# Two attentions, a ternary FFN and sixteen experts on one core: expert events by a table, masks on TensorE, the first attention in a finer order

## Chip, cores and metric

One core of one Trainium2 chip runs the whole program in one launch. The metric is the device time in microseconds of an execution; the kernel before took 1105.02 us as the median of 3 runs (1101.45 to 1107.82).

## What is computed

Four sequences of 512 tokens and 256 features pass through two layers. Cut to what matters:

```python
x = x + attention16(layernorm(x))      # 16 heads of 16, causal: mask = triu(neg, k=1)
x = x + ternary_ffn(layernorm(x))      # weights quantised to -s, 0, s; silu(up) * gate, 1024 wide
x = x + attention1(layernorm(x))       # one head of 256, biases, no mask
x = x + experts(layernorm(x))
# attention16
att = einsum('bhtd,bhsd->bhts', q, k) / sqrt(16) + mask
z = einsum('bhts,bhsd->bhtd', softmax(att), v);  return z @ Wo.T
# experts: 16 routed ones of width 176, weights of the best 4 by sigmoid(logits) + gate_b, and a shared one
h3 = silu((x @ w1) * (x @ w3));  routed = sum_e router_probs[e] * (h3 @ w2[e])
return silu(x @ w1_shared) * (x @ w3_shared) @ w2_shared + routed
```

## The kernel before

Everything is written out by hand. `program_order` (in the top of the file) makes one list, `ORDER`, of events; each of the five engines walks through this same list and emits its own instructions of every event, so an engine's instructions stand in the order of the events, and an event that is earlier in the list goes first on every engine. Two sets of semaphores count them: `l_*` for layer events, `e_*` for expert events.

**Layer events** of a batch b come from `layer_events`. `turn` n transposes the normalised tokens for product n; `qk` and `v` are the projections of the first attention, `tk`, `tq` transpose keys and queries of a group of two head pairs (four transposes of 128x128 per pair, line 1110), `sst` is a round: the scores of one pair for query tile u (line 1174, two products on 64 rows of the array, one a head) and, for the pair of the group before, the transposed scores for key tile u (line 1185). VectorE adds the causal mask to the scores of each head in place and takes their maximum into `peak` (line 790, one instruction a head); after a pair's four rounds `aux` (lines 796, 798) writes the negative maxima into two of the 64 columns of a head in `qkt`, as a high and a low part, and `tsq` transposes queries and maxima again, into `q2`; so the transposed scores come out with the maximum subtracted. ScalarE takes exp of them into `pt` (line 998), GpSimd zeroes what lies in the future on the diagonal block (line 616), `pv` multiplies by the values (line 1199), `to` transposes back (line 1207) and VectorE divides by the sums. `tz`, `wo`, `ln` 1: transposes, output product, first norm. `up`, `hl`, `down`, `x2`, `ln` 2, `bias`: the FFN, the second norm, and GpSimd's addition of the output bias to the residual (line 652). `qk1`, `v1`, `s1`, `ri`, `tp`, `ctx`, `out1`, `ln` 3: second attention and third norm. `logits`, `tl`, `route`, `tp2`: the router. A norm goes VectorE (statistics), GpSimd (rstd, lines 574 and 576), VectorE (`xn`, line 695), TensorE (`turn`, line 1124), ScalarE and VectorE (high and low part of `xt`, lines 972 and 767).

The order in the first attention is by groups: eight rounds, in which the scores of group g stand beside the transposed scores of group g-1, then `tk` and `tq` of the next group, `tsq` of this one, `pv` and `to` of the one before.

**Expert events.** The experts of a batch are 24 chunks of 128 hidden columns. Chunk n has three bursts, `("e", n, 0..2)`: six products 128x512 with w1 (line 1353), six with w3 (the same line), and twelve products 128x256 of chunk n-2's result `ys` with w2 (line 1367). Between them lies a chain with one buffer a step: ScalarE hx, VectorE gx (line 920), ScalarE tanh tx, GpSimd rx (line 665, times the routing weights), VectorE rx (line 910), ScalarE ys, GpSimd ys (line 658). During batch 1 the weights are split into a high and a low part (`w13s`, `w2s`: ScalarE, then GpSimd in lines 626 and 631) and kept in DRAM for the later batches.

The experts of batch b-1 are laid between the layer events of batch b: each layer event has a number `idle`, and `program_order` gives out bursts in proportion to the sum of these numbers so far. Batch 0's layers stand alone, batch 3's experts come last.

**PSUM.** `slots` gives every layer event that writes PSUM a pair of banks, in turn among four pairs in batch 0 and two later, when the experts hold the other four banks; `free` makes TensorE wait until the readers of the event that had the pair before are done.

Of the kernel before, what the change touches and what calls it, by code (L numbers as in the profile page):

```python
# [12 lines left out]
P = 128  # L13
# [8 lines left out]
NG = NP // 2  # L22
HS = 64
# [31 lines left out]
def layer_events(b):  # L55

    last = b == B - 1
    ev = []

    def add(idle, *event):  # L60
        ev.append((idle, event))

    def rounds(s, t):
        for i in range(2):
            for u in range(TJ):
                add(1.5, "sst", b, 2 * s + i if s is not None else None, 2 * t + i if t is not None else None, u)
            if s is not None:
                add(0, "aux", b, 2 * s + i)

    add(2.5, "turn", b, 0)  # L70
    if b:
        add(1.0, "tl", b - 1)
    add(1.5, "qk", b, 0)
    if b:
        add(0, "route", b - 1)
    add(0.3, "qk", b, 1)
    add(0.3, "v", b)
    add(1.2, "tk", b, 0)
    add(0.3, "tq", b, 0)
    if b:  # L80
        add(1.0, "tp2", b - 1)
    for g in range(NG + 1):
        rounds(g if g < NG else None, g - 1 if g else None)
        if g + 1 < NG:
            add(0.5, "tk", b, g + 1)
            add(0.5, "tq", b, g + 1)
        if g < NG:
            add(1.0, "tsq", b, g)
        if g:
            add(0.8, "pv", b, g - 1)  # L90
            add(1.0, "to", b, g - 1)
    add(1.5, "tz", b)
    add(1.2, "wo", b)
    add(0, "ln", b, 1)
    add(5.5, "turn", b, 1)
    for m in range(FM + 2):
        if m < FM:
            add(1.5 if m == 0 else 0.6, "up", b, m)
        if 1 <= m <= FM:
            add(0, "hl", b, m - 1)  # L100
        if m >= 2:
            add(0.3, "down", b, m - 2)
        if m == 3 and not last:
            add(0, "x_stats", b + 1)
    if b == 0:
        add(0, "cb")
    add(0, "x2", b)
    add(0, "ln", b, 2)
    add(0, "bias", b)
    add(6.0, "turn", b, 2)  # L110
    add(1.5, "qk1", b, 0)
    add(0, "qk1", b, 1)
    add(0.3, "v1", b)
    for g in range(2):
        add(0.8, "s1", b, g)
    add(0, "ri", b)
    for g in range(2):
        add(2.0, "tp", b, g)
    add(1.2, "ctx", b)
    add(1.2, "out1", b)  # L120
    add(0, "ln", b, 3)
    add(6.0, "turn", b, 3)
    if not last:
        add(0, "pads", b + 1)
        add(0, "x_norm", b + 1)
    add(1.2, "logits", b)
    if last:
        add(1.0, "tl", b)
        add(0, "route", b)
        add(3.0, "tp2", b)  # L130
    return ev


def first_events():
# [6 lines left out]
             ("tk", 0, 0): [("tern", 1)],  # L141
             ("tq", 0, 0): [("wsplit", 3), ("wsplit", 4)],
             ("sst", 0, 2, 0, 0): [("abs", 2)],
             ("sst", 0, 3, 1, 0): [("tern", 2)],
             ("x2", 0): [("ering",)]}
    for _, e in layer_events(0):
        out.append(e)
        out += extra.get(e, [])
# [16 lines left out]

def program_order():
    order = first_events()
    steps = [expert_events(n) for n in range(STEPS)]
    for b in range(1, B):
        events = layer_events(b)  # L170
        idle = sum(i for i, _ in events)
        left = [e for n in range(CHUNKS * (b - 1), CHUNKS * b) for e in steps[n]]
        bursts = sum(e[0] == "e" for e in left)
        seen, given = 0.0, 0
        routed = False
        for i, e in events:
            seen += i
            while left and given < bursts * seen / idle - 0.5:
                if left[0] == ("e", (b - 1) * CHUNKS + SHARED + 1, 0) and not routed:
                    break  # L180
                given += left[0][0] == "e"
                order.append(left.pop(0))
            order.append(e)
            routed |= e[0] == "tp2"
        order += left
    return order + [e for n in range(CHUNKS * (B - 1), STEPS) for e in steps[n]]


def signals(e):

    kind = e[0]
    if kind == "sst":
        s, t = e[2] is not None, e[3] is not None
        return (s + t, t, 2 * s, t)
    if kind == "e":
# [48 lines left out]
READ = {"tern": (0, 1), "turn": (2, 2), "qk": (4, 4), "v": (2, 0), "tk": (1, 1), "tq": (1, 1), "tsq": (1, 1), "pv": (1, 0), "to": (0, 2),  # L244
# [4 lines left out]
def slots():  # L249

    slot, held = {}, {}
    had = {}
    n = 0
    for e in ORDER:
        kind = e[0]
        if kind in EXPERT or not (kind in READ or kind in ("sst", "down", "tl")):
            continue
        b = e[1] if len(e) > 1 else 0
        ways = 4 if b == 0 and kind not in ("logits",) else 2
        if kind == "tl" and e[1] == 0:  # L260
            ways = 2
        if kind == "tp2":
            ways = 2
        if kind == "down":
            if e[2] == 0:
                n += 1
                slot[e] = n % ways
                held[e] = had.get(slot[e])
                had[slot[e]] = e
# [1152 lines left out]
```

## Times and profile before

| | |
|---|---|
| median of 3 runs | 1105.02 us (1101.45 to 1107.82) |
| the profiled execution's own time | 1103.37 us |
| its span in the profile | 1101.6 us |
| busy: TensorE, VectorE, ScalarE, GpSimd | 919.4, 559.4, 441.6, 442.2 us |
| mean granted clock of TensorE | 0.932 of 2.4 GHz |
| chain that ended last, by engine | PE 58%, DVE 16%, POOL 14%, ACT 6% |

PE is TensorE's products and PEld its weight loads, DVE VectorE, ACT ScalarE, POOL GpSimd, SP the queue of transfers. Products are pipelined and their ends are modelled, so a busy TensorE is not one at its peak; idle time is put down to what released the engine. Idle time of an engine that is not the bottleneck costs nothing.

### The profile page before, as it was taken

What the parts mean: (1) busy time and instruction counts of PE and PEld (TensorE: products, weight loads), DVE (VectorE), ACT (ScalarE), POOL (GpSimd) and SP (SyncE); (2) the same over time, 40 slices, a digit from 0 to 9 for tenths busy, and PEclk for the clock granted to TensorE, in tenths of its full rate; (3) what the DMA queues carried; (4) which work ended last, traced back from release to release, by engine and by line L of the source; (5) the groups of instructions that cost most, each with busy time, mean ns of one, the idle gap of its engine ahead of it and who ended that gap; (6) DMA issues with size and microseconds to landing.
All of it is one profiled execution on the core that took longest, in us unless ns stands there. A gap on an engine that the chain in (4) does not pass through costs nothing.

```text
span 1101.6 us, 15246 instructions
## 1 busy us (share of the span) xinstructions
PE 919.4 (83%) x5444; PEld 727.3 (66%) x5444; DVE 559.4 (51%) x1409; ACT 441.6 (40%) x764; POOL 442.2 (40%) x496
## 2 busy tenths in 40 slices
PE   5487877788888778898898897979888987979996
PEld 4353666566655667776666676967666776967885
DVE  5964545475552543556555454566555354553332
ACT  5334222354545333343445333433444432423442
POOL 3412331055666454422334445032333344044564
PEclk9677889799989898999999999989999998999998
DMA  6000010154445313326334322124333322138773
GB/s 215 1 1 1 20 29 1 58 180 148 154 158 170 112 54 105 115 72 195 103 112 130 134 77 85 60 68 140 124 112 119 123 75 76 62 92 268 243 248 119
DMA packets 55115, 120.04 MB, mean 109 GB/s; under 512 B 5568, under 2 KB 14400, under 8 KB 55040
## 3 DMA queue, kind: packets, MB, share of 16 engines
q1 hardware_dynamic: 55040, 119.06, 33.6%
q8 instruction: 44, 0.72, 0.3%
q14 instruction: 31, 0.25, 0.1%
HBM read 96.63 MB, written 22.41 MB: 108 GB/s over the span
## 4 chain that ended last, share of the span: by engine, by line
PE 58%; DVE 16%; POOL 14%; ACT 6%; issue 3%; DMA 2%; POOLq 0%; DVEq 0%; SPq 0%; ACTq 0%
PE ps L1353 15%; PE ps L1101 11%; PE ps L1367 9%; PE ps L1110 5%; PE ps L1237 5%; DVE ps L790 4%; POOL ys L658 4%; POOL rx L665 4%; PE ps L1199 4%; PE ps L1300 2%; DVE rx L910 2%; ACT pt L998 2%; DMA w<-w_split 2%; PE ps L1247 2%; PE ps L1174 2%
## 5 line engine op out<-in xcount | busy, mean ns | idle before, releaser
L1353 PE MATMUL ps<-xe,w 128*128 128x512 f32 x1152 | 312.6, 412 | 26.7 <-POOL w L626 15.3
L1353 PEld LDWEIGHTS ps<-xe,w 128*128 128x128 f32 x1152 | 212.0, 194 | 80.9 <-POOL w L626 17.7
L1367 PE MATMUL ps<-w,ys 128*128 128x256 f32 x1152 | 164.8, 294 | 37.8 <-POOL w L631 16.1
L1367 PEld LDWEIGHTS ps<-w,ys 128*128 128x128 f32 x1152 | 151.9, 198 | 50.9 <-issue 20.6
L658 POOL TENSOR_TENSOR ys<-rx,ys 128x512 fp32r<-128x512 f32 x96 | 123.2, 1284 | 154.3 <-ACT ys L1072 154.3
L790 DVE CUSTOM_DVE_ANT_0 ps<-ps,causal 128x128 f32<-128x128 f32 (+3 forms) x256 | 119.6, 516 | 53.5 <-PE ps L1174 49.5
L910 DVE SCALAR_TENSOR_TENSOR rx<-tx,rx 128x512 f32<-128x512 f32 x88 | 65.9, 749 | 133.3 <-POOL rx L665 130.6
L998 ACT ACTIVATE pt<-ps 128x1024 f32<-128x1024 f32 (+3 forms) x128 | 88.5, 707 | 99.4 <-PE ps L1185 99.1
L616 POOL TENSOR_SCALAR_AFFINE_SELECT pt<-pt 128x256 f32<-128x256 f32 x128 | 57.6, 454 | 174.6 <-ACT pt L998 173.7
L665 POOL TENSOR_TENSOR rx<-gx,routing 128x512 f32<-128x512 f32 x88 | 113.3, 1288 | 28.0 <-POOL ys L658 13.5
L1072 ACT ACTIVATE ys<-rx 128x512 fp32r<-128x512 f32 x96 | 60.2, 627 | 92.2 <-DVE rx L910 86.3
L1110 PE MATMUL ps<-ident,qkt 128*128 128x128 f32 x384 | 62.8, 326 | 19.6 <-DVE peak L790 18.3
L1059 ACT ACTIVATE tx<-gx 128x512 f32<-128x512 f32 x88 | 55.2, 627 | 52.6 <-DVE gx L920 51.0
L1174 PE MATMUL ps<-keys,q 64*128 64x128 f32 (+3 forms) x256 | 54.1, 426 | 23.0 <-DVE peak L790 14.5
L1110 PEld LDWEIGHTS ps<-ident,qkt 128*128 128x128 f32 x384 | 54.5, 170 | 27.3 <-DVE peak L790 23.6
L1065 ACT ACTIVATE hx<-ps 128x512 f32<-128x512 f32 x88 | 52.2, 593 | 49.5 <-PE ps L1353 49.4
L920 DVE TENSOR_TENSOR gx<-ps,hx 128x512 f32<-128x512 f32 x88 | 60.4, 686 | 12.2 <-PE ps L1353 10.6
L646 POOL TENSOR_TENSOR hs<-hid,hs 128x512 fp32r<-128x512 f32 x32 | 41.1, 1285 | 60.4 <-ACT hs L1016 60.4
L1174 PEld LDWEIGHTS ps<-keys,q 64*128 64x128 f32 x256 | 24.9, 194 | 55.4 <-DVE peak L790 25.6
L1101 PE MATMUL ps<-wq,xt 128*128 128x256 f32 (+1 forms) x288 | 52.8, 343 | 8.0 <-DVE prob L707 6.3
L1101 PEld LDWEIGHTS ps<-wq,xt 128*128 128x128 f32 x288 | 45.2, 202 | 15.2 <-DVE prob L707 7.6
L574 POOL TENSOR_TENSOR vareps<-mv,epsc 128x2 f32<-128x2 f32 x32 | 6.2, 195 | 120.4 <-DVE mv L679 120.4
(153 smaller groups left out, 1297.5 us busy)
## 6 DMA issues: line engine op xcount, KB each, us to landing
w<-w_split SPq DMA_DIRECT2D x72, 512.0 KB, 4.4
routing<-routing_kept SPq DMA_DIRECT2D x88, 256.0 KB
w<-w_split SPq DMA_DIRECT2D x72, 256.0 KB, 4.0
w_split<-w SPq DMA_DIRECT2D x24, 512.0 KB, 4.1
raw<-w_in SPq DMA_DIRECT2D x24, 256.0 KB, 3.3
w_split<-w SPq DMA_DIRECT2D x24, 256.0 KB, 3.3
raw<-w_in SPq DMA_DIRECT2D x24, 128.0 KB, 3.1
xin<-x_in SPq DMA_DIRECT2D x4, 512.0 KB, 3.7
```

What stands on the lines that cost most here:

```text
L658: pool.tensor_tensor(ys[:, n % 2, 1], rx[:], ys[:, n % 2, 0].bitcast(F32), ALU.subtract)\
L665: pool.tensor_tensor(rx[:], gx[:], routing[:, (n - 1) % RR], ALU.mult).then_inc(e_pool, 1)
L790: dve.tensor_tensor_reduce(scores, scores, causal[:, P * (TJ - 1 - u):T], 1.0, NEG, ALU.add, ALU.max, peak[:, p % 2, u, h:h + 1]).then_inc ...
L910: dve.scalar_tensor_tensor(rx[:], tx[:], 1.0, rx[:], ALU.add, ALU.mult).then_inc(e_vector, 1)
L920: dve.tensor_tensor(gx[:], ps[:, G_BANK], hx[:], ALU.mult).then_inc(e_vector, 1)
L998: act.activation(pairs_pt(p, u), ps[:, bank:bank + 2, 0:T - P * u], ACT.Exp, scale=0.25)\
L1072: act.activation(ys[:, (n - 1) % 2, 0], rx[:], ACT.Copy).then_inc(e_scalar, 1)
L1101: mm = pe.matmul(to, left(l, kh), right(r, kh), start=n == 0, stop=n == len(terms) - 1)
L1110: mm = pe.transpose(ps[:, bank, P * j:P * (j + 1)], qkt[:, j, h:h + 2].rearrange("p h c -> p (h c)").bitcast(F32), ident[:])
L1174: mm = pe.matmul(ps[:, bank + h, 0:P * (u + 1)], q1[rows, s % 2, P * u:P * (u + 1)], keys[rows, s % 4, 0:P * (u + 1)], start=True, stop=True)
L1353: mm = pe.matmul(ps[:, (U_BANK, G_BANK)[k]], w13[:, n % R13, 4 * l + 2 * k + kh], xe[:, b % 2, q, kh], start=i == 0, stop=i == len(terms) - 1)
L1367: mm = pe.matmul(by_tokens(SUM_BANK + j // 2)[:, j % 2], ys[:, n % 2, l, P * j:P * (j + 1)], w2[:, n % R2, q], start=c == 0 and i == 0 and ...
```

## The change

Three things are changed.

- **The order of the experts.** The numbers `idle` are gone. `BESIDE` has, for batches 1 to 3, one number for each layer event: how many expert events stand ahead of it. (The expert events between layer events include `w13s` and `w2s`.)
- **The masks.** VectorE's addition of the mask is gone, with the tile `causal`. TensorE adds the mask to the scores: `pick` and `future` are bf16 tiles of 64 rows for each half of the diagonal block (`pick[:, i]` selects query rows 64i to 64i+63, `future[:, i]` holds the mask's values there), made by GpSimd and copied to the other 64 partitions by two small transfers; four products 64x128 a round accumulate on the diagonal block of the two heads. VectorE reduces both heads in one instruction, to the negative maximum.
- **The first attention.** Rounds are no longer pairs of two groups: `s` (scores) of round r stand beside `st` (transposed scores) of round r-10, and `tkq` and `tsq` work on one pair, `pv` and `to` on a group as before. `tkq` is copied out by VectorE (keys) and ScalarE (queries), `tsq` by ScalarE alone.

```diff
+LAG = 10
...
-    for g in range(NG + 1):
-        rounds(g if g < NG else None, g - 1 if g else None)
...
+    add("tkq", b, 1)
+    for r in range(NP * TJ + LAG):
+        p, u = divmod(r, TJ)
+        if r >= LAG and (r - LAG) % (2 * TJ) == 0 and r > LAG:
+            add("pv", b, (r - LAG) // (2 * TJ) - 1)
+        if p < NP:
+            add("s", b, p, u)
+        if u == TJ - 1 and p < NP:
+            add("aux", b, p)
+        if r >= LAG:
+            add("st", b, *divmod(r - LAG, TJ))
+        if r >= LAG and (r - LAG) % (2 * TJ) == 1 and r > LAG + 1:
+            add("to", b, (r - LAG) // (2 * TJ) - 1)
+        if u == 1 and 1 <= p <= NP:
+            add("tsq", b, p - 1)
+        if u == 1 and 2 <= p + 1 < NP:
+            add("tkq", b, p + 1)
...
+BESIDE = {
+    1: (
+         0, 0, 4, 0, 3, 1, 0, 0, 2, 0, 0, 0, 1, 2, 0, 0, 1, 0, 0, 0, 0, 2, 1, 1, 0, 0, 2, 0, 2, 0, 0, 1, 0, 1, 0, 1,
...
 def program_order():
     order = first_events()
-    steps = [expert_events(n) for n in range(STEPS)]
+    beside = [e for n in range(STEPS) for e in expert_events(n)]
     for b in range(1, B):
...
-            while left and given < bursts * seen / idle - 0.5:
...
+        for count, e in zip(BESIDE[b], layer_events(b)):
+            order += beside[:count] + [e]
+            del beside[:count]
+    return order + beside
...
-                    for h in range(2):
-                        scores = ps[:, bank + h, 0:P * (u + 1)]
-                        dve.tensor_tensor_reduce(scores, scores, causal[:, P * (TJ - 1 - u):T], 1.0, NEG, ALU.add, ALU.max,
-                                                 peak[:, p % 2, u, h:h + 1]).then_inc(l_vector, 1)
+                    dve.tensor_reduce(negm[:, p % 2, u], ps[:, bank:bank + 2, 0:P * (u + 1)], X, ALU.max,
+                                      negate=True).then_inc(l_vector, 1)
...
+                elif kind == "tsq":
+                    b, p = e[1:]
+                    act.wait_ge(l_psum, value(PE, e))
+                    act.activation(q2[:, p % 2], ps[:, bank_of(e)], ACT.Copy).then_inc(l_scalar, 1)
...
+                elif kind == "s":
+                    b, p, u = e[1:]
+                    bank = bank_of(e)
+                    free(e)
...
+                    for h in range(2):
+                        rows = slice(HS * h, HS * (h + 1))
+                        pe.matmul(ps[:, bank + h, 0:P * (u + 1)], q1[rows, p % 2, P * u:P * (u + 1)],
+                                  keys[rows, p % 4, 0:P * (u + 1)], start=True, stop=False)
...
                     for i in range(2):
...
                         for h in range(2):
                             rows = slice(HS * h, HS * (h + 1))
...
+                            mm = pe.matmul(ps[:, bank + h, P * u:P * (u + 1)], pick[rows, i], future[rows, i],
+                                           start=False, stop=i == 1)
+                    mm.then_inc(l_psum, 1)
```

What this does to the order of the instructions is shown at three places. The rows are output<-inputs with the shape of the output; `w` stands for an expert's weights, `qkt` for the heads' rows of queries and keys, `pick` and `future` for the mask tiles.

TensorE in batch 0's first attention, before: the end of one group and the start of the next.

```order
L1185 MATMUL ps<-q,keys 128x512 x2
L1174 MATMUL ps<-keys,q 128x256 x2
L1185 MATMUL ps<-q,keys 128x384 x2
L1174 MATMUL ps<-keys,q 128x384 x2
L1185 MATMUL ps<-q,keys 128x256 x2
L1174 MATMUL ps<-keys,q 128x512 x2
L1185 MATMUL ps<-q,keys 128x128 x2
L1110 MATMUL ps<-ident,qkt 128x128 x24
L1199 MATMUL ps<-pt,vh 32x512 x4
```

The same place after the change.

```order
L1177 MATMUL ps<-future,pick 128x128 x4
L1188 MATMUL ps<-q,keys 128x256 x2
L1169 MATMUL ps<-keys,q 128x256 x2
L1177 MATMUL ps<-future,pick 128x128 x4
L1188 MATMUL ps<-q,keys 128x128 x2
L1104 MATMUL ps<-ident,qkt 128x128 x12
L1202 MATMUL ps<-pt,vh 32x512 x4
```

The 24 transposes at a group's end have become 12 after every four rounds, and four mask products follow each pair of score products.

TensorE in batch 1 from the last down products to the turn after the second norm (lines 1247 and 1250 are `down`, 1124 and 1118 `turn`), before.

```order
L1247 MATMUL ps<-tdown,hs 128x256 x24
L1353 MATMUL ps<-xe,w 128x512 x6
L1367 MATMUL ps<-w,ys 128x256 x12
L1353 MATMUL ps<-xe,w 128x512 x12
L1124 MATMUL ps<-ident,xn 128x128 x8
```

And after.

```order
L1250 MATMUL ps<-tdown,hs 128x256 x16
L1370 MATMUL ps<-w,ys 128x256 x12
L1356 MATMUL ps<-xe,w 128x512 x12
L1370 MATMUL ps<-w,ys 128x256 x12
L1118 MATMUL ps<-ident,xn 128x128 x8
```

Four bursts stand in this gap in both; a second product is now the first and the last of them.

GpSimd at the same norm (574, 576 and 571, 573 are the norm's rstd, 652 and 653 the bias, 626, 631 and 627, 632 the split weights), before.

```order
L574 TENSOR_TENSOR vareps<-mv,epsc 128x2
L576 TENSOR_TENSOR rstd<-vareps,halfc 128x2
L652 TENSOR_TENSOR xres<-xres,bo 128x1024
L631 TENSOR_TENSOR w<-raw,w 128x256
L626 TENSOR_TENSOR w<-raw,w 128x512
L658 TENSOR_TENSOR ys<-rx,ys 128x512
L665 TENSOR_TENSOR rx<-gx,routing 128x512
```

And after.

```order
L659 TENSOR_TENSOR ys<-rx,ys 128x512
L666 TENSOR_TENSOR rx<-gx,routing 128x512
L632 TENSOR_TENSOR w<-raw,w 128x256
L571 TENSOR_TENSOR vareps<-mv,epsc 128x2
L573 TENSOR_TENSOR rstd<-vareps,halfc 128x2
L571 TENSOR_TENSOR vareps<-mv,epsc 128x2
L573 TENSOR_TENSOR rstd<-vareps,halfc 128x2
L627 TENSOR_TENSOR w<-raw,w 128x512
L653 TENSOR_TENSOR xres<-xres,bo 128x1024
```

The steps of a chunk and the split of w2 have moved from behind the bias to ahead of the norm.

## Rows read from the trace of the kernel before

**Rows 1.** The page: busy time of each engine, share of the span, instructions.
```profile
PE 919.4 (83%) x5444; PEld 727.3 (66%) x5444; DVE 559.4 (51%) x1409; ACT 441.6 (40%) x764; POOL 442.2 (40%) x496
```
**Rows 2.** Stretches: length, busy PE, PEld, DVE, ACT, POOL; clock; DMA; GB/s.
```profile
28.00:110.00 82.00, 56.76 (x362) 35.89 (x362) 54.16 (x176) 32.68 (x52) 22.90 (x35) 0.73 0.00 1
...
200.00:988.00 788.00, 678.96 (x4082) 536.10 (x4082) 409.40 (x1052) 325.90 (x577) 325.83 (x358) 0.95 0.35 112
988.00:1101.00 113.00, 100.78 (x576) 88.20 (x576) 35.85 (x53) 42.50 (x69) 60.59 (x47) 0.98 0.68 215
```
**Rows 3.** Waits of TensorE, 200 to 988: us in total, times, longest.
```profile
PE ps L1110 <- DVE peak L790: 18.0, 12, 2.2
PE ps L1367 <- POOL w L631: 16.1, 9, 7.5
PE ps L1353 <- POOL w L626: 15.3, 7, 4.0
PE ps L1353 <- DVE gx L920: 10.5, 4, 3.6
PE ps L1367 <- POOL ys L658: 9.5, 3, 6.4
PE ps L1174 <- DVE peak L790: 7.2, 11, 1.0
PE ps L1101 <- DVE prob L707: 6.3, 3, 2.1
PE ps L1237 <- DVE xt L767: 4.2, 3, 1.7
...
PE ps L1101 <- DVE xt L814: 3.6, 3, 1.7
...
PE ps L1101 <- DVE xt L767: 2.4, 3, 1.8
```
**Rows 4.** Timeline of TensorE, batch 0's first attention: start, us, instructions.
```profile
65.64 0.33 PE L1174 MATMUL ps<-keys,q 64*128 64x128 f32 x2
...
72.85 5.38 PE L1110 MATMUL ps<-ident,qkt 128*128 128x128 f32 x24
...
78.16 2.44 PE L1199 MATMUL ps<-pt,vh 128*32 128x512 f32 x32
...
81.98 0.33 PE L1174 MATMUL ps<-keys,q 64*128 64x128 f32 x2
```
**Rows 5.** Chain of waits, in order of time: start, us, what; batch 1 and the tail.
```profile
266.65 1.75 PE ps L1110 x16
...
1006.64 1.43 PE ps L1367 x12
1008.08 2.75 PE ps L1353 x12
```
**Rows 6.** Timeline of TensorE, two rounds in batch 0.
```profile
67.80 0.50 PE L1174 MATMUL ps<-keys,q 64*128 64x512 f32 x2
...
68.13 0.28 PE L1185 MATMUL ps<-q,keys 64*128 64x128 f32 x2
```
**Rows 7.** Groups by line and shape: busy, mean ns of one, idle before and releaser.
```profile
L790 DVE CUSTOM_DVE_ANT_0 ps<-ps,causal 128x512 f32<-128x512 f32 x64 | 43.3, 716 | 11.3 <-PE ps L1174 7.3 <-PE ps L1185 3.7
...
L790 DVE DVE_READ_ACCUMULATOR2_ANT peak<- 128x1 f32 x256 | 35.8, 140 | 0.0
...
L870 DVE TENSOR_REDUCE nm<-ps 128x1 f32<-128x512 f32 x16 | 11.1, 691 | 9.6 <-PE ps L1101 9.3
```
**Rows 8.** Timeline: TensorE's turn after a norm that stands alone, batch 0.
```profile
117.07 2.02 PE L1124 MATMUL ps<-ident,xn 128*128 128x128 f32 x8 [3.50 <-DVE xn L695]
```
**Rows 9.** The page's groups: a chunk's two steps on GpSimd and one on VectorE.
```profile
L658 POOL TENSOR_TENSOR ys<-rx,ys 128x512 fp32r<-128x512 f32 x96 | 123.2, 1284 | 154.3 <-ACT ys L1072 154.3
L910 DVE SCALAR_TENSOR_TENSOR rx<-tx,rx 128x512 f32<-128x512 f32 x88 | 65.9, 749 | 133.3 <-POOL rx L665 130.6
...
L665 POOL TENSOR_TENSOR rx<-gx,routing 128x512 f32<-128x512 f32 x88 | 113.3, 1288 | 28.0 <-POOL ys L658 13.5
```

More of the change, by code:

```diff
@@ L58, in layer_events, with add @@
     ev = []
[L60 to L70, printed above, removed]
+    def add(*event):
+        ev.append(event)
+    add("turn", b, 0)
     if b:
-        add(1.0, "tl", b - 1)
-    add(1.5, "qk", b, 0)
+        add("tl", b - 1)
@@ L92, in layer_events @@
[L92 to L95, printed above, removed]
+        add("route", b - 1)
+    add("qk", b, 1)
+    add("v", b)
+    add("tkq", b, 0)
+    if b:
+        add("tp2", b - 1)
+    add("tkq", b, 1)
[15 more added lines that the diff above has]
+            add("tkq", b, p + 1)
@@ L96, in layer_events @@
+    add("pv", b, NG - 1)
+    add("to", b, NG - 1)
+    add("tz", b)
+    add("wo", b)
+    add("ln", b, 1)
+    add("turn", b, 1)
     for m in range(FM + 2):
         if m < FM:
-            add(1.5 if m == 0 else 0.6, "up", b, m)
+            add("up", b, m)
         if 1 <= m <= FM:
-            add(0, "hl", b, m - 1)
+            add("hl", b, m - 1)
         if m >= 2:
-            add(0.3, "down", b, m - 2)
+            add("down", b, m - 2)
         if m == 3 and not last:
-            add(0, "x_stats", b + 1)
+            add("x_stats", b + 1)
@@ L105, in layer_events @@
     if b == 0:
[L106 to L113, printed above, removed]
+        add("cb")
+    add("x2", b)
+    add("ln", b, 2)
+    add("bias", b)
+    add("turn", b, 2)
+    add("qk1", b, 0)
+    add("qk1", b, 1)
+    add("v1", b)
     for g in range(2):
-        add(0.8, "s1", b, g)
-    add(0, "ri", b)
+        add("s1", b, g)
+    add("ri", b)
     for g in range(2):
-        add(2.0, "tp", b, g)
@@ L404, in program @@
         consts = sem("consts")
+        halves = sem("halves")
+        halves_copied = sem("halves_copied")
         x_loaded = sem("x_loaded")
@@ L441, in half, with bank_of @@
             return slice(HALF * g, HALF * (g + 1))
-        def bank_of(e, part=""):
-            return 2 * (SLOT[e] if e[0] == "down" else SLOT[e, part])
+        def bank_of(e):
+            return 2 * SLOT[e]
         def to_xt(b, n):
@@ L506, in _ @@
                     sp.dma_start(gb[:], t["gate_b"].to_broadcast([P, NE])).then_inc(bias_loaded, 16)
+                    sp.wait_ge(halves, 4)
+                    for m in (pick, future):
+                        sp.dma_start(m[HS:P], m[0:HS]).then_inc(halves_copied, 16)
                 elif kind == "wsplit" and e[1] == 1:
@@ new lines, in _ @@
+                    mm.then_inc(l_psum, 1)
+                elif kind == "st":
+                    b, p, u = e[1:]
+                    bank = bank_of(e)
+                    free(e)
+                    if u == 0:
+                        pe.wait_ge(l_scalar, value(SC, ("tsq", b, p)))
+                    for h in range(2):
+                        rows = slice(HS * h, HS * (h + 1))
+                        mm = pe.matmul(ps[:, bank + h, 0:T - P * u], keys[rows, p % 4, P * u:P * (u + 1)],
+                                       q2[rows, p % 2, P * u:T], start=True, stop=True)
+                    mm.then_inc(l_psum, 1)
@@ L1194, in _ @@
                     for u in range(TJ):
[L1195 removed]
+                        pe.wait_ge(l_pool, value(GP, ("st", b, 2 * g + 1, u)))
                         for i in range(2):
```

236 lines of the change are left out of this document (85 added, 151 removed), and 17 rows, old and new, of tables (BESIDE, kind).

## Prediction

> **What bounds the kernel now.** Read the page's busy line first: TensorE is busy 83% of a span of 1101.6 us, the next engine, VectorE, 51% [rows 1]. So the questions are where TensorE idles, and what it would be made to do in addition. The stretches come next [rows 2]: in 28 to 110 the first attention of batch 0 runs alone, TensorE busy 56.8 of 82 us at a granted clock of 0.73 of 2.4 GHz; 200 to 988 holds the layers of batches 1 to 3 with the experts of the batch before, 679 of 788 us busy, so 109 idle, clock 0.95; the tail from 988 is experts alone, 100.8 of 113 busy. Then ask, of 200 to 988, who ended each idle time of TensorE [rows 3]. Four kinds show. (a) Score tiles that VectorE's mask and maximum, line 790, has not freed: 18.0 + 7.2 = 25.2 us. (b) Hand-offs round the norms and products, where the expert bursts that should fill the gap wait themselves or none stands there: gx 10.5, ys 9.5, xt 4.2 + 3.6 + 2.4, together 30.2, and of the 31.4 for the expert weights w (16.1 + 15.3) the two longest, 7.5 + 4.0, so 41.7. (c) The second qk product, behind the router's first step: 6.3. (d) The other 19.9 for w, nearly all in batch 1, where weights are split.
>
> **Attention of batch 0.** A group of two pairs takes from 65.64 to 81.98, 16.3 us; from 72.85 on TensorE does 24 transposes (5.38), the value product (2.44) and four transposes back, and no score [rows 4]. That is 9.1 us in which VectorE, the limit of the 7.2 before, has almost nothing to do. In the new order 12 transposes stand between every four rounds. A group then costs TensorE 24 transposes, 5.4 at this stretch's pace or 24 x 0.109 = 2.6 at that of 1.75 us for 16 [rows 5]; 2.4 for values; 0.9 or 0.4 for the four back; and eight rounds. A round's two streams are 320 columns wide on average: 320/512 of 2.75/12 = 0.229 us [rows 5], 0.143 each, if the two heads of a pair run together. They nearly do: two 512-wide products start at 67.80 and the next at 68.13 [rows 6]; 0.33 us, where one is 0.229 and two in a row are 0.46; so 0.1 more per pair. With 0.22 for the masks (next part) a round is 0.143 + 0.143 + 0.2 + 0.22 = 0.71, and eight are 5.7. The group: 14.4 with slow transposes, 11.1 with fast ones, against 16.3: 1.9 to 5.2 saved, four times. A clock of 0.73 lies about halfway between 1.2 and 2.4 GHz, so I take 3.5 x 4 = 14, less 1 for a lag of ten rounds where eight were: **13 saved**. Bounds: 22 with the fast clock and cheap masks, 0 with the slow clock and dear ones. VectorE doesn't become the limit: a reduction of 512 columns takes 0.691 us [rows 7], so two heads of 320 about 0.86, 6.9 a group, and 1.4 for two copies of keys. The copies of q1 and q2 all go to ScalarE, 16 copies a batch where 12 were: costed at nothing, since ScalarE is busy 326 of the 788 us [rows 2]; with that cover gone, 16 more passes over 512 columns at some 0.69 [rows 7], 11 us in all.
>
> **Masks on TensorE.** Each of the 128 score rounds gets four products of 128 columns with weights of their own, two by two on the two halves of the rows. No row shows a bf16 product. Lower bound: the stream alone, 128/512 x 0.229 = 0.057 for the two heads together, 0.115 a round. Upper: four one after another at the price of a 128-column transpose, 0.109 [rows 5], 0.44 a round. The transpose is the nearest row, since it too loads 128 weight columns for 128 moving ones, and two heads run together [rows 6]: 2 x 0.109 = 0.22. In batches 1 to 3, 96 rounds: **21 us added** (11 to 42). Batch 0 has its share above.
>
> The twelve second products of an expert take 1.43 us, 0.119 for 256 columns, where the stream is 0.115 [rows 5]: their weight loads are hidden, though each uses the rows of the product before. The Trainium skill (TensorE: Matmul & The Clock Gate, Part 3) says that a weight load overlaps products in flight only where the row groups differ; by that rule the second mask of a head would pay for load and stream, and the sum would stay at 21 or more, where by the row it would fall to 11. Row and rule differ, and the measurement decides between them for 256 columns; I keep 21, for want of a row of 128 columns whose load is hidden.
>
> On VectorE one reduction over both heads replaces two masked maxima (0.716 each at 512 columns) and two reads of the accumulator (0.140 each) [rows 7]. The wait (a) shrinks through this, and because transposes come by twelves between rounds: **15 of 25.2 saved** (0 to 25).
>
> **The table.** It moves the experts' bursts and doesn't drop any; 81 stand behind batch 3's last turn in both orders. In batch 1's second norm now, one burst runs behind the last down product; the next, a second product, waits 7.5 us [rows 3] for weights that GpSimd splits behind the bias addition, and two more follow it before the turn. In the new order four bursts stand there, the weight work for them ahead of the bias. A norm alone keeps TensorE idle 3.5 us [rows 8]; three bursts of 2.75/2 or 1.43 us [rows 5] are 4.2, so a gap is covered where the bursts are ready. They go into all nine norms, between the attention's last transposes and wo, and before up. The chunks' own chain must supply them; it does so in the tail at 2.75 + 1.43 = 4.18 us a chunk. So of (b) I take two thirds: **28 saved** (0 to 42). (c): two bursts, 2.8 us, now stand between the qk products: **5 of 6.3 saved**. (d): 48 bursts where 53 stood in batch 1's first attention, so less asked of GpSimd there, but the same weight splits: **5 of 19.9** (0 to 10). Where a gap closes, what is late next is the norm itself, queued behind these bursts' steps on VectorE and GpSimd. Tail and start change by nothing: the fills and two small copies of the mask tiles have 28 us until the first score.
>
> **Sum.** -13 + 21 - 15 - 28 - 5 - 5 = -45 us. The profiled execution took 1103.37, of which 1101.6 is the span, 1.65 under the median of the runs, 1105.02; against its own time this gives 1058.4, and 1060 as a median.
>
> **Rivals.**
> A, norms late (slower): in the new order expert steps stand ahead of the norm on GpSimd and VectorE, which take work in order. If each of nine norms finds one unfinished chunk before it (1.28 + 1.29 on GpSimd, 0.75 on VectorE [rows 9]), 3.3 x 9 = 30 us are added, and the 28 of (b) aren't saved: 1060 + 58 = 1118. Without those 28 the change is worth 17, so it turns into a loss from 17/9 = 1.9 us a norm. For it: the wait of 7.5 us comes from just such a queue, behind the bias. Against: the new order puts the bias last.
> B, dear masks: each product by itself, 42 instead of 21, and with them no gain in batch 0: 1060 + 21 + 13 = 1094. For it: no row shows a change between two types of weights. Against: heads run together in [rows 6].
> C, nearly all gaps filled: (a) 25, (b) 42, (c) 6, and masks at 11: 10 + 14 + 1 + 10 = 35 more, 1025. For it: the tail shows bursts without a gap. Against: a static order meets GpSimd's weight splits in batch 1.
> D, the table does only part of what it says, since bursts wait for their own chunk (gx and ys already end 20 us of idle time in [rows 3]): a third of (b), 14, and 5 of (a): 14 + 10 = 24 less, 1084.
>
> **Chances.** The forecast 0.43 (its own range 1046 to 1075), C 0.20, D 0.14, B 0.13, A 0.10. The range runs from 1020, which is C with 5 more of (d), past B to 1100; A and what lies beyond C are left out, under 0.2. A measurement of this kernel tells about 0.5%, 5.5 us, from no change: above 1110.5 is slower, 0.11 (A, and B with some late norms); 1099.5 to 1110.5 the same, 0.05 (between B and A); faster 0.84.
>
> **What would show it.** In the profile of the changed kernel: batch 0's wo comes near 97 us instead of 110; the waits of transposes and scores for VectorE fall from 25 us to some 10; the second norm of batch 1 shows no wait over 3 us; a round of scores is followed by the next product some 0.22 us later than now; the stretch from the first expert to the last layer is about 32 us shorter; the tail is as long as now. Wrong would be: a pair of mask products over 0.2 us (B); TensorE waiting for xn at the turns (A), or for gx and ys as long as before (D); VectorE still idle through blocks of transposes in batch 0.

## The result, and the profile after

The changed kernel takes 981.78 us (median of 4 runs, 978.87 to 983.69) against 1105.55 us of the kernel before in the same comparison: a ratio of 0.888 [0.885, 0.892]. The sign was right, the size was not: 124 us were gained where 45 were forecast, and the time lies 38 us under the range.

Of the page of the kernel after: the busy line (engine, us, share of the span, instructions), the row of TensorE's granted clock in 40 slices, in tenths of full speed, the chain that ended last by engine, and the group of the score maxima (us, mean ns of one, idle before):

```profile
PE 897.9 (92%) x5956; PEld 717.3 (73%) x5956; DVE 533.4 (55%) x1009; ACT 451.8 (46%) x780; POOL 442.0 (45%) x500
PEclk9689798899999999999999999999999999999999
...
PE 73%; DVE 12%; POOL 6%; ACT 4%; DMA 3%; issue 2%; POOLq 0%; DVEq 0%; SPq 0%; ACTq 0%
...
L788 DVE TENSOR_REDUCE negm<-ps 128x2 f32<-128x256 f32 (+3 forms) x128 | 102.8, 820 | 78.2 <-PE ps L1177 77.8
```

TensorE has 512 more instructions (the mask products) and yet 21.5 us less busy time than in [rows 1]. The clock row hints at why: from the ninth slice on, where the experts begin, no slice is under nine tenths. (The table below shows it.) The chain is 73% TensorE where it was 58%. One maximum over two heads takes 0.82 us on average, near the 0.86 that the prediction worked out, and VectorE waits for TensorE there, not TensorE for it. The stretches that answer to [rows 2] (us, busy us of PE, PEld, DVE, ACT, POOL, then the mean granted clock, share and rate of the transfers):

```profile
28.00:100.00 72.00, 53.08 (x490) 35.37 (x490) 47.09 (x76) 34.94 (x56) 20.22 (x35) 0.83 0.01 1
190.00:868.00 678.00, 662.94 (x4475) 529.21 (x4476) 392.37 (x756) 334.01 (x589) 329.80 (x360) 1.00 0.42 131
868.00:977.00 109.00, 97.69 (x557) 83.87 (x556) 33.39 (x50) 41.39 (x67) 58.44 (x46) 1.00 0.76 216
```

The middle stretch, layers beside experts, is 678 us long where it was 788; 15 us of it are idle where 109 were, and its clock is 1.00 where it was 0.95. Who ended these 15 us, in the view that answers to [rows 3] (waits of TensorE in 190 to 868: us, times, longest):

```profile
PE ps L1118 <- DVE xn L696: 5.5, 6, 1.2
PE ps L1188 <- DVE xn L804: 1.4, 2, 0.9
PE ps L1356 <- POOL w L627: 1.3, 2, 1.1
PE ps L1188 <- ACT pt L999: 1.1, 3, 0.4
PE ps L1356 <- DVE gx L920: 0.7, 1, 0.7
PE ps L1169 <- DVE negm L788: 0.7, 2, 0.3
```

The waits for score tiles (25.2 us before; `negm`, the negative maximum, now frees them), for gx and ys (20.0), for the router's first step (6.3) and for the weights (31.4) have all but gone. The timeline of TensorE around batch 1's second norm, where the wait of 7.5 us stood (start, us, instructions, in brackets idle time before and its releaser):

```profile
360.90 2.91 PE L1356 MATMUL ps<-xe,w 128*128 128x512 f32 x12
363.65 1.60 PE L1370 MATMUL ps<-w,ys 128*128 128x256 f32 x12
365.08 0.60 PE L1118 MATMUL ps<-ident,xn 128*128 128x128 f32 x4
366.82 0.76 PE L1118 MATMUL ps<-ident,xn 128*128 128x128 f32 x4 [1.14 <-DVE xn L696]
367.34 1.63 PE L1356 MATMUL ps<-xe,w 128*128 128x512 f32 x6
```

Bursts run up to the turn; what is late next is the norm, by 1.1 us, and that is all.

**What the middle stretch consists of.** The trace lists the stretches in which TensorE was granted 1.2 GHz, the lower of its two levels. The table cuts each trace at the first expert product and at the last transposition of the router; idle, busy and "busy at 1.2 GHz" are summed from its records, one profiled execution each. The same twelve products take 2.93 us at that clock and 1.43 at full speed (shown below), so half of the busy time at 1.2 GHz is counted as lost, and "work" is busy less that half.

| kernel | median us | stretch | idle | busy | of it at 1.2 GHz | work |
|---|---|---|---|---|---|---|
| before | 1105.6 | 782.6 | 108.1 | 674.5 | 58.2 | 645 |
| finer attention alone | 1070.7 | 749.2 | 81.5 | 667.8 | 39.0 | 648 |
| table alone | 1022.7 | 706.3 | 49.0 | 657.3 | 24.4 | 645 |
| both, masks on VectorE | 982.6 | 664.0 | 17.4 | 646.6 | 0 | 647 |
| **after** | 981.8 | 672.9 | 14.0 | 658.8 | 0 | 659 |
| after, without the table | 1063.7 | 752.4 | 72.0 | 680.4 | 39.3 | 661 |
| after, norms first | 1028.5 | 720.2 | 42.6 | 677.6 | 40.0 | 658 |

Work is 645 to 648 us without mask products and 658 to 661 with them, whatever the order. The same sum over the runs below that the table leaves out gives 647 for `mask_none`, 648 for `bursts_first`, 644 for `splits_early` and 660 for `splits_late`. All else is idle time and the slow products. So 110 us of the stretch went like this: idle time -94, slow products -29 (half of 58.2), mask products and the rest +13. The first expert starts 9.9 us sooner (200.2, now 190.3), and the tail (from the last transposition of the router to TensorE's last product) is 4.7 us shorter, which is not explained.

Where slow products stand can be read in the kernel before, at its longest wait. First its timeline of TensorE, then two of its stretches (columns as above):

```profile
416.99 2.93 PE L1367 MATMUL ps<-w,ys 128*128 128x256 f32 x12 [7.54 <-POOL w L631]
```
```profile
417.00:420.00 3.00, 3.00 (x13) 3.00 (x14) 0.00 (x0) 0.00 (x0) 2.83 (x3) 0.50 0.53 148
424.00:430.00 6.00, 5.76 (x35) 4.96 (x34) 2.64 (x4) 2.98 (x6) 3.46 (x3) 1.00 0.35 96
```

Twelve second products take 2.93 us behind the gap, at a granted clock of 0.50, where they take 1.43 in [rows 5]. So this gap costs its own length and, on these products alone, 1.5 us more. Not every gap does: of the 18 waits of 2 us or more in this stretch of the kernel before, ten have a stretch at 1.2 GHz right behind them. In sum, 108 us of idle time went with 29 us lost to slow products.

### The profile page after: what moved, and what is told of

The parts are those of the page before. It is cut to its first block, busy times and chain, and to the rows that moved or that the text cites. A ratio compares the mean times of both kernels' runs of the same rounds, so it can differ in the third digit from the quotient of the medians.

```text
span 977.1 us, 15921 instructions
## 1 busy us (share of the span) xinstructions
PE 897.9 (92%) x5956; PEld 717.3 (73%) x5956; DVE 533.4 (55%) x1009; ACT 451.8 (46%) x780; POOL 442.0 (45%) x500
## 4 chain that ended last, share of the span: by engine, by line
PE 73%; DVE 12%; POOL 6%; ACT 4%; DMA 3%; issue 2%; POOLq 0%; DVEq 0%; SPq 0%; ACTq 0%
PE ps L1356 21%; PE ps L1096 12%; PE ps L1370 11%; PE ps L1240 5%; PE ps L1104 5%; PE ps L1202 4%; PE ps L1188 3%; PE ps L1169 3%; PE ps L1303 3%; DVE negm L788 2%; PE ps L1250 2%; DVE xn L696 2%; POOL rx L666 2%; POOL ys L659 1%; DMA w<-w_split 1%
## 5 line engine op out<-in xcount | busy, mean ns | idle before, releaser
L1356 PE MATMUL ps<-xe,w 128*128 128x512 f32 x1152 | 298.8, 401 | 2.3 <-POOL w L627 1.3
L1356 PEld LDWEIGHTS ps<-xe,w 128*128 128x128 f32 x1152 | 206.5, 188 | 50.9 <-issue 4.7
L1370 PE MATMUL ps<-w,ys 128*128 128x256 f32 x1152 | 158.1, 287 | 7.3 <-DMA w<-w_split 3.7
L1370 PEld LDWEIGHTS ps<-w,ys 128*128 128x128 f32 x1152 | 146.2, 190 | 17.8 <-DMA w<-w_split 6.9
L788 DVE TENSOR_REDUCE negm<-ps 128x2 f32<-128x256 f32 (+3 forms) x128 | 102.8, 820 | 78.2 <-PE ps L1177 77.8
L1060 ACT ACTIVATE tx<-gx 128x512 f32<-128x512 f32 x88 | 55.2, 628 | 25.6 <-DVE gx L918 23.8
L1169 PE MATMUL ps<-keys,q 64*128 64x128 f32 (+3 forms) x256 | 49.7, 391 | 11.0 <-DVE keys L783 6.6
L1104 PE MATMUL ps<-ident,qkt 128*128 128x128 f32 x384 | 54.0, 290 | 3.4 <-DVE qkt L796 2.7
L1188 PE MATMUL ps<-q,keys 64*128 64x512 f32 (+3 forms) x256 | 49.6, 402 | 6.9 <-DVE xn L804 2.6
L1104 PEld LDWEIGHTS ps<-ident,qkt 128*128 128x128 f32 x384 | 45.8, 149 | 8.1 <-DVE qkt L796 3.3
L1013 ACT ACTIVATE tanh<-ps,thalf 128x512 f32<-128x512 f32 x32 | 22.1, 690 | 60.7 <-PE ps L1240 60.7
```

Source lines behind the costliest of these rows:

```text
L788: dve.tensor_reduce(negm[:, p % 2, u], ps[:, bank:bank + 2, 0:P * (u + 1)], X, ALU.max, negate=True).then_inc(l_vector, 1)
L1104: mm = pe.transpose(ps[:, bank, P * j:P * (j + 1)], qkt[:, j, h:h + 2].rearrange("p h c -> p (h c)").bitcast(F32), ident[:])
L1169: pe.matmul(ps[:, bank + h, 0:P * (u + 1)], q1[rows, p % 2, P * u:P * (u + 1)], keys[rows, p % 4, 0:P * (u + 1)], start=True, stop=False)
L1188: mm = pe.matmul(ps[:, bank + h, 0:T - P * u], keys[rows, p % 4, P * u:P * (u + 1)], q2[rows, p % 2, P * u:T], start=True, stop=True)
L1356: mm = pe.matmul(ps[:, (U_BANK, G_BANK)[k]], w13[:, n % R13, 4 * l + 2 * k + kh], xe[:, b % 2, q, kh], start=i == 0, stop=i == len(terms) - 1)
L1370: mm = pe.matmul(by_tokens(SUM_BANK + j // 2)[:, j % 2], ys[:, n % 2, l, P * j:P * (j + 1)], w2[:, n % R2, q], start=c == 0 and i == 0 and ...
```

## The experiments

The kernel before took 1100 to 1106 us (medians) in the four comparisons; each ratio is against it, and each interval is the 95% one. A difference in us between runs of two comparisons can be off by as much as these medians differ.

**What the masks cost.** In `mask_none` the mask products are left out: the maximum is then over future keys too, and the future is still zeroed behind the exponential (line 617). `mask_twice` adds both halves of the mask twice, with 8 products a round in place of 4 (the indices 0, 1, 0, 2 stand for the halves 0, 1, 0, 1). In `mask_vector` VectorE adds the mask and takes the maximum as before, in the new order and table.

```diff
 mask_none
-                    for i in range(2):
-                        for h in range(2):
...
-                            mm = pe.matmul(ps[:, bank + h, P * u:P * (u + 1)], pick[rows, i], future[rows, i],
-                                           start=False, stop=i == 1)
 mask_twice
-                    for i in range(2):
+                    for i in (0, 1, 0, 2):
...
 mask_vector
-                    dve.tensor_reduce(negm[:, p % 2, u], ps[:, bank:bank + 2, 0:P * (u + 1)], X, ALU.max,
-                                      negate=True).then_inc(l_vector, 1)
+                    for h in range(2):
+                        scores = ps[:, bank + h, 0:P * (u + 1)]
+                        dve.tensor_tensor_reduce(scores, scores, causal[:, P * (TJ - 1 - u):T], 1.0, NEG, ALU.add, ALU.max,
+                                                 negm[:, p % 2, u, h:h + 1]).then_inc(l_vector, 1)
```

> The changed kernel without the four mask products a round (the scores' maximum then covers the future too; 512 products and their weight loads fewer). My prediction took 0.22 us a round, of which 128 rounds would be 28 us: about 954 us. Rival, by the changed kernel's timeline, where four mask products start at 277.24 and the next product at 277.33: 0.09 us a round, 12 us at most: 970 to 975 us. If the masks lie beside waits altogether: 980 to 983 us, no change.

Measured: 972.92 us (971.16 to 976.83), ratio 0.884 [0.880, 0.888].

> The changed kernel with each mask product issued twice (eight a round; the result is the same). At 0.22 us a round: about 1010 us. At 0.09 us: 990 to 995 us. Hidden altogether: 982 us.

Measured: 992.65 us (986.32 to 997.79), ratio 0.900 [0.896, 0.905].

> The changed kernel with the mask back on VectorE, one masked maximum a head as before, in the new order and with the table. If moving the mask to TensorE is what closed TensorE's waits for VectorE (25 us before), about 1000 us or more; if the order did it, VectorE's time lies beside other work and, with the mask products gone, 970 to 985 us.

Measured: 982.58 us (981.5 to 983.31), ratio 0.892 [0.887, 0.896].

So all 512 mask products cost about 9 us, and as many again 11; the two runs of one comparison, without and with twice as many, lie 19.7 us apart, or 9.9 for 512. The expectations for 0.09 us a round held, those for 0.22 did not. Between the first expert and the last router the busy time is 647.0 us without them, 658.8 with, 669.1 with twice as many: 10 to 12 us for 96 rounds, 0.11 to 0.12 a round. That is the lower bound of the prediction (0.115, the stream alone) and half of the value taken (0.22). The timelines show it, in two places of the kernel after:

```profile
269.41 0.28 PE L1177 MATMUL ps<-future,pick 64*128 64x128 bf16 x4
269.63 1.69 PE L1356 MATMUL ps<-xe,w 128*128 128x512 f32 x6
...
276.95 0.44 PE L1169 MATMUL ps<-keys,q 64*128 64x384 f32 x2
277.24 0.29 PE L1177 MATMUL ps<-future,pick 64*128 64x128 bf16 x4
277.33 0.48 PE L1188 MATMUL ps<-q,keys 64*128 64x512 f32 x2
```

and in the kernel with eight:

```profile
274.04 0.40 PE L1177 MATMUL ps<-future,pick 64*128 64x128 bf16 x8
274.37 1.66 PE L1356 MATMUL ps<-xe,w 128*128 128x512 f32 x6
...
281.94 0.40 PE L1177 MATMUL ps<-future,pick 64*128 64x128 bf16 x8
282.15 0.48 PE L1188 MATMUL ps<-q,keys 64*128 64x512 f32 x2
```

The next product of 64 rows starts 0.09 us behind the first of four of them and 0.21 behind the first of eight; an expert's product of 128 rows 0.22 and 0.33. Either way four more products cost 0.11 to 0.12. The Trainium skill (TensorE: Matmul & The Clock Gate, Part 3) lets a weight load overlap products in flight only where the row groups differ; here the second mask of a head loads its weights on the rows that the first one uses, and what is measured (0.11 to 0.12 a round) is the stream alone (0.115). The measurement goes against the rule.

Moving the mask to TensorE gains next to nothing by itself in the new order: 982.6 us with the mask on VectorE, 981.8 with it on TensorE. The waits for score tiles, which the expectation asks about, are down all the same in `mask_vector` (195 to the end):

```profile
PE ps L1161 <- DVE negm L780: 2.8, 6, 0.5
...
PE ps L1172 <- DVE negm L780: 0.6, 1, 0.6
```

So the new order and the table do it with the masks still on VectorE. In the middle stretch the products cost 12 us (work 659 against 647). They come back in three places: 3.4 us less idle time there, a first expert at 190.3 us where `mask_vector` has 196.3, and a tail of 109.4 us against 114.9.

**The parts alone.** `rule_order` is the changed kernel with the old proportional rule for the experts. `pipeline_only` is the kernel before with the finer attention alone (masks on VectorE, old rule). In both the finer order's events bear the `idle` numbers of the old rule's, translated (0.94 for `s` and for `st`, and so on). `table_old_attention` is the kernel before with the table's counts at every layer event outside the first attention, and within it as many expert events as the table has there, spread by the old rule.

```diff
 rule_order, against the kernel after
-        for count, e in zip(BESIDE[b], layer_events(b)):
-            order += beside[:count] + [e]
+        for i, e in events:
+            seen += i
+            while left and given < bursts * seen / idle - 0.5:
...
 table_old_attention, against the kernel before
+        inner = ("tk", "tq", "sst", "tsq", "pv", "to", "aux")
...
+        mine = AT_ATTENTION[b]
...
+            if e[0] in inner or e == ("tp2", b - 1):
+                seen += i
+                count = int(mine * seen / total + 0.5 - given)
...
+            else:
+                count = AT_LAYER[b].get(e, 0)
+            order += beside[:count] + [e]
```

> The changed kernel with the experts laid out by the rule of the kernel before (idle numbers of before, those of a round shared by its two events) instead of the table. Theory that the table closed the gaps round norms and products: 1050 us or more, with waits for gx, ys and w of some 40 us or more back in 190 to the last layer. Rival, that the finer order alone lets the bursts come on time: 1000 us or less, with those waits under 15 us.

Measured: 1063.72 us (1060.77 to 1067.17), ratio 0.965 [0.960, 0.970].

> The kernel before with the finer order of the first attention alone: masks on VectorE and the experts by the old rule. If the three parts add up with the table worth most: about 1075 us (13 us from batch 0's attention and some 15 from the waits for VectorE in the other batches). If the finer order is what matters: 1020 us or less.

Measured: 1070.67 us (1066.53 to 1073.71), ratio 0.973 [0.969, 0.977].

> The kernel before, its attention untouched, with as many expert events ahead of each event outside the first attention as the table puts there, and the rest spread through the attention by the old numbers. If closing the gaps round norms, products and router is worth what they showed (48 us of TensorE's waits between 200 and 988): 1055 to 1065 us. If the gaps only move into the attention: 1090 us or more.

Measured: 1022.73 us (1019.46 to 1024.58), ratio 0.929 [0.925, 0.933]. This is far under both cases that were expected. The first of them counted 48 us of waits at their own length; by the table above idle time fell by 59 us and the loss to slow products by 17.

The other two runs came out as their first cases had it. The table is worth 82 us where the rest of the change stands (1063.7 to 981.8) and 79 where it doesn't (1022.7 against 1101.6 in that comparison); the finer attention is worth some 31 alone and, with the masks, 41 beside the table. The waits of TensorE in the stretch 190 to 942 of `rule_order` bring back the prediction's kinds (b), (c) and (d), with nearly the same numbers as in [rows 3]; the score tiles alone (`negm`, 25.2 us before) are down:

```profile
PE ps L1366 <- POOL w L637: 14.6, 10, 4.0
PE ps L1380 <- POOL w L642: 11.9, 6, 7.6
PE ps L1366 <- DVE gx L928: 10.5, 4, 3.6
PE ps L1380 <- POOL ys L669: 9.2, 2, 6.4
PE ps L1106 <- DVE prob L718: 6.3, 3, 2.1
PE ps L1114 <- DVE negm L798: 5.7, 9, 1.3
```

and `table_old_attention`, 198 to 905, has lost most of those (7.6 us of waits for split weights are left) and kept the score tiles:

```profile
PE ps L1181 <- DVE peak L797: 17.3, 18, 1.7
PE ps L1117 <- DVE peak L797: 9.1, 6, 2.3
PE ps L1131 <- DVE xn L702: 6.2, 7, 1.2
PE ps L1374 <- POOL w L638: 6.0, 4, 4.6
```

So the table closes the waits (b), (c) and (d), as the prediction had it. Of the waits (a) the finer order alone leaves 12.9 us of 25.2 (`pipeline_only`), with the masks' move 5.7 (`rule_order`), with the table in place of that move 3.4 (`mask_vector`).

**The norms' windows.** `norms_first` is the changed kernel with the expert events between the last product ahead of a norm and its turn put behind the norm (and the bias addition) on every engine, still ahead of the turn. `bursts_first` is the kernel before with the reverse: in each norm's window two bursts are put ahead of the norm's own steps and the rest behind; in the second norm's two stand ahead of `x2`, one between `x2` and `ln` 2, and `bias` comes last. (`first` is the place of the window's third burst.)

```diff
 norms_first
+        if e[0] in ("wo", "out1") and b or e[0] == "down" and b and e[2] == FM - 1:
+            inside = True
+        elif e[0] == "turn" and e[2]:
+            out += held
+            held, inside = [], False
+        if inside and e[0] in ("e", "out", "w13s", "w2s"):
+            held.append(e)
 bursts_first
+            out += experts[:first]
...
+                out += layer + experts[first:]
```

> The changed kernel with the expert events of the three norms' windows put behind the norm (and the bias) in the order, as in the kernel before, in batches 1 to 3. If the place ahead of the norm is what closes its gap: nine gaps of 3 to 7 us come back, 1010 to 1030 us. If the bursts cover the gap from either place: 982 to 990 us.

Measured: 1028.54 us (1025.76 to 1031.36), ratio 0.935 [0.931, 0.939].

> The kernel before with only this changed: the expert events of the norms' windows go ahead of the norm's steps on every engine, and the bias last, as the table has it. By the waits before (27 us for gx, ys and w at the norms): 1075 to 1085 us. If the norm then waits behind the experts' steps instead: 1100 us or more.

Measured: 1079.89 us (1072.72 to 1083.23), ratio 0.982 [0.978, 0.987].

Both came out as their first cases had it. The order of nine windows alone costs the changed kernel 47 us, and gains the old one 22. `norms_first` has 28.6 us more idle time and the same work; the other 19 or so go to products at 1.2 GHz, 40 us of them where there were none. TensorE in its batch 1, at the first norm:

```profile
327.30 2.93 PE L1386 MATMUL ps<-w,ys 128*128 128x256 f32 x12 [4.72 <-POOL w L648]
```

The rival "norms late" had this the wrong way round: it is the expert's steps behind a norm on GpSimd and VectorE that leave TensorE idle, not the norm behind them.

**Is the slow clock a price, or only beside it?** `norms_first_filled` is `norms_first` with 125 useless 128x512 products (not 120, as the expectation says) of constants by the rows of the batch before, issued just before the waits in these windows, about as many as fit the gap. They stand for no work of the kernel, and what TensorE waits for should come no sooner.

```diff
+                    if e in FILL:
+                        at, bank, count = FILL[e]
...
+                        for i in range(count):
+                            pe.matmul(ps[:, bank_of(bank)], tup[:, i % 2, 0:P], xe[:, (at - 1) % 2, 0, i % 2],
+                                      start=True, stop=True)
```

> This is the kernel with the expert events put behind the norms (1028.5 us), and in its nine windows 120 useless 128x512 products (0.24 us each at the full clock) on constants and the previous batch's rows, issued just before the wait at which TensorE stood idle, about as long as that gap. They do no work that anything needs, and the waits behind them end when they did. Theory (a gap costs twice: its own length, and products at half speed behind it): the stretches of half clock behind the nine gaps are gone, the first twelve products behind a gap take about 1.5 us in place of 2.93, and the time falls by 10 to 20 us, to 1008 to 1019. Rival (only the idle time counts, the slow clock behind a gap is a coincidence or is not on the path): the time stays at 1028 or rises by a few us, where the products outlast their gap.

Measured: 1016.04 us (1014.38 to 1018.29), ratio 0.923 [0.921, 0.926]: 12.5 us faster than `norms_first` by doing more. Its timeline at the same place, and the stretches right behind the gap, of `norms_first` first:

```profile
322.13 4.24 PE L1379 MATMUL ps<-xe,tup 128*128 128x512 f32 x18
327.08 1.70 PE L1414 MATMUL ps<-w,ys 128*128 128x256 f32 x12 [0.70 <-POOL w L666]
```
```profile
327.00:330.00 3.00, 2.70 (x12) 2.70 (x13) 1.48 (x2) 0.63 (x1) 3.00 (x3) 0.50 0.47 127
330.00:334.00 4.00, 4.00 (x18) 3.54 (x17) 1.98 (x3) 2.13 (x5) 1.98 (x3) 0.63 0.86 300
```
```profile
327.00:329.00 2.00, 1.92 (x16) 1.93 (x17) 1.26 (x2) 0.63 (x1) 2.00 (x3) 1.00 0.36 95
```

The products behind the wait begin at the same time (327.30 and 327.08), but twelve of them take 1.70 us in place of 2.93, at a clock of 1.00 in place of 0.50, and the next 4 us are at 0.63 in `norms_first`. Over the whole stretch:

```profile
191.00:899.00 708.00, 689.59 (x4579) 548.58 (x4579) 385.01 (x751) 330.03 (x586) 327.22 (x358) 1.00 0.39 125
```

689.6 us busy, less 29.95 of the useless products (the trace's stretch for their line), is 659.6: the work of the table above. Idle time and useless products together are 48.4 us, where `norms_first` is idle for 42.6: the waits got no shorter, and yet 12.5 of the 20 us that it loses to slow products came back. So the slow clock is a price of its own, and it is lost on the path. The Trainium skill (TensorE: Matmul & The Clock Gate, Part 1, on oscillation) tells of a kernel whose waits for loads send the array back to half its clock each time, and counts half of the time so spent as lost; the constant work in the table agrees with that.

**The weights' splits.** `splits_late` moves each of batch 0's weight splits in the changed order to just ahead of the next expert burst; `splits_early` moves them in the order before to just behind the burst before.

```diff
 splits_late
+        if e[0] in ("w13s", "w2s") and e != ("w13s", 0):
+            held.append(e)
+            continue
+        if e[0] == "e":
+            out += held
+            held = []
 splits_early
+            at = max(i for i, f in enumerate(out) if f[0] in ("e", "w13s", "w2s"))
+            out.insert(at + 1, e)
```

> The changed kernel with each of batch 0's expert weight splits (ScalarE's rounding and POOL's difference) moved from where the table put it to just ahead of the next expert event, where it can come into the path. Theory that the table's place for the splits is worth what the waits of TensorE for the split weights took before (19.9 us): 995 to 1005 us. Rival, that the splits are hidden wherever they stand because the buffers are several deep: 980 to 985 us. Rival, that the wait brings slow products behind it: above 1005 us.

Measured: 991.75 us (990.32 to 993.6), ratio 0.901 [0.899, 0.903].

> The kernel before with each split moved forward to just behind the expert event before it; nothing else changes. If the place of the splits alone made the waits for split weights (19.9 us), the time falls to 1080 to 1090 us (more, if slow products go with them: 1070). If the waits come from ScalarE and POOL being busy with the attention and the norms whatever the order, or from the raw weights' loads, it stays within 5 us of 1102.

Measured: 1093.07 us (1089.14 to 1095.11), ratio 0.993 [0.990, 0.996].

Both lie between the cases that were expected. The place of the splits is worth 10 us in the changed kernel and 7 in the old one, where it leaves 17.2 us of waits for split weights (9.2 + 8.0) of the 31.4 in [rows 3], and gx rises from 10.5 to 17.6: half of what goes comes back as waits for gx. Its products at 1.2 GHz have not fallen (67.7 us busy, by the sum of the table). `splits_late` brings back eleven waits, none over 1.1 us, and no slow product:

```profile
PE ps L1369 <- POOL w L640: 7.0, 11, 1.1
```

So the place of the splits by itself is the smaller part of it. `rule_order`, which has the bursts where the old rule puts them, has 26.5 us of waits for split weights; the table, which sets bursts and splits together, leaves under 2.

## Why the prediction was wrong

- **What bounds the kernel, and what each part acts on**: right in the main. TensorE was and is the bound; (b), (c) and (d) went with the table (`rule_order`, `table_old_attention`). (a) was given to the finer order and the masks' move; the finer order closes half of it, and the table closes most of the rest without the masks' move.
- **Batch 0's attention, 13 saved**: 9.9 measured, but not for the reason given, so the near hit is partly luck. `wo` is at 100.6 us where 97 was forecast. From the first score product to `wo` takes 82.4 us before, 81.8 and 79.2 with the finer order and the masks on VectorE (`pipeline_only`, `mask_vector`), 75.8 without any mask (`mask_none`) and 72.4 after. So the finer order alone gives 1 to 3 us there; the rest came with the masks' move, which the prediction had booked on TensorE as a cost. Summed as in the table, idle time fell from 25.6 to 19.3 us and busy time at 1.2 GHz from 32.5 to 17.0, while work rose from 40.5 to 44.6.
- **Masks, 21 added**: mis-sized, 10 to 12 (the mask runs). The row of the 256-wide products with hidden loads should have been preferred to that of the transposes.
- **(a) 15, (b) 28, (c) 5, (d) 5, together 53 of idle time**: mis-sized, 94. This is the largest error, 41 us. Discounts (two thirds of (b), a quarter of (d)) were put on without a row behind them; in fact nearly all of the four kinds, 93 us, closed. (d) was thought to hang on the amount of splitting; the amount stayed, and with the order changed the wait went. A static order does meet GpSimd's splits in batch 1, but 1.3 us of that wait is all that shows after.
- **The step that was missing** is the price of slow products: the sum took idle time at its own length. The clock of 0.95 was quoted from [rows 2] and not followed further: it means that about a tenth of 788 us ran at 1.2 GHz. 58.2 us of that were busy, half of them lost, and they went with the gaps: 29 us more. Rival C, nearly all gaps filled, 1025 us, is the nearest case; less the rest of (d), 15, and these 29 it is 981. That this meets the measured time is luck in part, since batch 0 gave 3 us less than forecast and the tail, put at nothing, 5 more.
- **The sum of the errors**: the profiled executions lie 124.5 us apart where 45 were forecast. Of the 80 between, 41 are idle time, 29 slow products, 8 masks and 5 the tail, less 3 in batch 0.
- **Rivals**: A, norms late, and D, bursts that wait for their own chunk, fell with the waits after (xn 5.5 us in the stretch, gx 0.7). B, dear masks, fell with the mask runs.
- **What would show it**: the waits for score tiles in the stretch fell to under 1 us where 10 were forecast; the second norm of batch 1 shows no wait over 3 us, as forecast; the tail is 4.7 us shorter where no change was; the stretch is 110 us shorter where 32 were.

Of the kernels run, the one without mask products is the fastest, 972.92 us. The maximum that it subtracts is over future keys too, so a row whose future scores lie far above its own would lose precision; the changed kernel has no such condition.

## What to carry to other kernels

Where TensorE is the bound and its granted clock is under 1 in a stretch, look for more than the gaps' own length: sum the busy time at 1.2 GHz in the trace, and count half of it with the waits (here 29 us beside 108). In an order that several engines take in turn, try the steps that feed the next products ahead of a norm's, not behind them (here worth 47 us in the new order, 22 in the old). And see what is left over by comparing the busy time less the slow half, which here no order changed by more than some 5 us.

## What was not expected of the hardware

- **More products, faster.** In batch 0's first attention, which TensorE does alone, the seven kernels without mask products are granted 0.70 to 0.74 in the stretch 28 to 100, with the old order and the new; the six with them 0.79 to 0.86. The kernel after has 0.83 (its row stands above). In the same stretch `mask_none`, whose attention is otherwise the same, shows:

```profile
28.00:100.00 72.00, 51.90 (x338) 33.04 (x342) 46.17 (x73) 34.17 (x56) 21.14 (x35) 0.72 0.00 1
```

It has less to do and starts its first expert at 194.2 us, the kernel after at 190.3 (190.1 to 192.5 in the other kernels with masks on TensorE). One profile of each kernel shows this; what in the mask products goes with the higher clock was not tried apart, and stays open.
- A bf16 product of 64 rows and 128 columns with weights of its own costs no more than its stream between fp32 products: 0.11 to 0.12 us for four, two by two on the halves of the rows.
- Useless products in a gap pay: 125 of them, 29.95 us of busy time, made a kernel 12.5 us faster.
